# Layers 1 to 3 of a four-layer cross-attention kernel: new step times, eight tiles under way, another order rule

**Profile.** How to read it: one execution, slowest core, us unless ns; L and a number is a source line. 1 busy time by engine, 2 the same in 40 slices (tenths; PEclk the granted TensorE clock), 3 DMA queues, 4 the chain that set the end, 5 groups by cost and what they waited for, 6 DMA issues and landing times.

```text
span 1792.8 us, 29445 instructions
## 1 busy us (share of the span) xinstructions
PE 1544.7 (86%) x11159; PEld 1400.9 (78%) x11160; DVE 715.5 (40%) x1436; ACT 544.2 (30%) x995; POOL 626.5 (35%) x995
## 2 busy tenths in 40 slices
PE   7789878982999999599879899988469999999994
PEld 6577757871999999488778888867359999999993
DVE  2457335733111112556655766655421111111113
ACT  3213122210222221254455455543112222222220
POOL 2011101016444442633543544353134444444440
PEclk9799988995999999699887999997579999999997
DMA  9210011026877653100000000000032402142004
GB/s 333 81 47 4 11 52 47 1 83 234 306 259 258 224 191 99 36 1 1 7 7 4 5 7 7 1 7 7 6 153 93 153 29 70 45 162 94 21 18 146
DMA packets 84690, 148.35 MB, mean 83 GB/s; under 512 B 32250, under 2 KB 67519, under 8 KB 77570
## 3 DMA queue, kind: packets, MB, share of 16 engines
q0 software_dynamic: 32256, 98.11, 15.7%
q1 hardware_dynamic: 52354, 49.15, 8.4%
HBM read 237.19 MB, written 32.15 MB: 150 GB/s over the span
## 4 chain that ended last, share of the span: by engine, by line
PE 69%; DVE 12%; POOL 7%; DMA 5%; issue 4%; ACT 3%; DVEq 0%; SPq 0%; POOLq 0%; ACTq 0%
PE banks L2044 16%; PE banks L1757 13%; PE banks L2053 7%; PE banks L1765 6%; PE banks L1924 5%; POOL xn L835 3%; PE banks L1748 3%; PE banks L1910 2%; PE banks L1884 2%; PE banks L1942 2%; PE banks L1866 1%; PE banks L1897 1%; POOL rstd L834 1%; DVE mx L1192 1%; PE banks L1973 1%
## 5 line engine op out<-in xcount | busy, mean ns | idle before, releaser
L2044 PE MATMUL banks<-x_inT,w_in 128*128 128x128 f32 x2560 | 292.2, 277 | 0.4 <-DMA w_in<-w_in,load_now 0.2
L2044 PEld LDWEIGHTS banks<-x_inT,w_in 128*128 128x128 f32 x2560 | 288.9, 193 | 1.6 <-issue 0.5
L1757 PE MATMUL banks<-xnT,w_in 128*128 128x128 f32 x1536 | 175.2, 277 | 0.0
L1757 PEld LDWEIGHTS banks<-xnT,w_in 128*128 128x128 f32 x1536 | 173.5, 193 | 0.4
L1569 DVE TENSOR_TENSOR hid<-banks,act 128x512 f32<-128x512 f32 x80 | 55.4, 692 | 280.7 <-ACT act L1124 280.7
L897 ACT ACTIVATE xnT<-banks 128x256 f32<-128x256 f32 x208 | 74.5, 384 | 232.5 <-PE banks L1648 128.3
L2053 PE MATMUL banks<-w_out,hid 128*128 128x256 f32 x640 | 141.5, 379 | 0.0
L897 ACT ACTIVATE probsT<-banks 128x512 f32<-128x512 f32 (+4 forms) x210 | 99.3, 503 | 109.8 <-PE banks L1910 52.5
L2053 PEld LDWEIGHTS banks<-w_out,hid 128*128 128x128 f32 x640 | 120.2, 190 | 15.4
L1924 PE MATMUL banks<-v_bd,probsT 128*128 128x51 f32 x960 | 127.8, 294 | 4.4 <-ACT probsT L897 4.2
L1924 PEld LDWEIGHTS banks<-v_bd,probsT 128*128 128x128 f32 x960 | 125.3, 212 | 7.8 <-issue 4.1
(11 more groups left out here) (265 smaller groups left out, 2647.1 us busy)
## 6 DMA issues: line engine op xcount, KB each, us to landing
sorted_dram<-zeros SPq DMA_DIRECT2D x6, 1024.0 KB, 10.2
xn<-sorted_dram SPq DMA_DIRECT2D x48, 128.0 KB, 4.5
y_dram<-qT SPq DMA_DIRECT2D x48, 128.0 KB, 1.7
xn_dram<-xn POOLq DMA_DIRECT2D x32, 128.0 KB, 2.0
rows<-y_dram SPq DMA_DIRECT2D x8, 512.0 KB, 6.9
rel_dram<-rel_q SPq DMA_DIRECT2D x2, 1632.0 KB, 6.2
band_dram<-rel_q SPq DMA_DIRECT2D x2, 1264.0 KB, 4.4
x_all<-x SPq DMA_DIRECT2D x2, 1024.0 KB, 9.5
```

What stands on the lines that cost most here:

```text
L1757: last = mm(ps[s][:, a, f * P:f * P + P], w[:, kc, f * P:f * P + P], xnT[s][:, kc, :], start=kc == 0, stop=kc == KC - 1)
L2044: last = mm(ps[2 * s + 1 - n][:, a, f * BLK:(f + 1) * BLK], w_in3[s][:, a, kc, at:at + P], x_inT[s][:, kc, :], start=kc == 0, stop=kc == K ...
```

**Timings so far.**

| | before |
|---|---|
| time, median of 3 runs | 1798.33 us (1796.04 to 1808.05) |
| time of the profiled execution | 1794.45 us, span 1792.8 us |
| PE busy | 1544.7 us, 86% of the span |
| PE weight load busy | 1400.9 us, 78% |
| DVE busy | 715.5 us, 40% |
| ACT busy | 544.2 us, 30% |
| POOL busy | 626.5 us, 35% |
| mean granted clock of PE | 0.909 |

**Task.**

```python
x = x + _L0_xattn_ref(_layernorm(x), ctx, ...)        # 16 heads of 64, relative positions
x = x + _L0_ffn_ref(_layernorm(x), ...)               # 32 experts, top 1, and a shared expert
x = x + _L1_xattn_ref(_layernorm(x), ctx, ctx, ...)   # 16 heads of 16, causal, softmax over 77 keys
x = x + _L1_ffn_ref(_layernorm(x), ...)               # x@U1@V1+b1, gelu, @U2@V2+b2 (rank 64, width 1024)
x = x + _L2_xattn_ref(_layernorm(x), ctx, ctx, ...)   # as layer 1
x = x + _L2_ffn_ref(_layernorm(x), rhs)               # rows and columns rounded to int8 steps, 256 x 256 matmul
x = x + _L3_xattn_ref(_layernorm(x), ctx, ctx, mask, ...)  # as layer 1, masked keys instead of causal
x = x + _L3_ffn_ref(_layernorm(x), ...)               # 8 experts of width 1024, top 2
```

**Modification.** The step times in `steps2` are replaced by others. Eight tiles are under way instead of six. The scheduler still takes the step that can start first; among steps that could start at the same time it took the oldest tile, and now does so only as long as a tile has not begun, and after that takes the step with the longest chain of work still behind it. The eighth lane's buffers lie over buffers that only the building of keys and values uses, so its two memsets wait for that, and the order of those weights in memory is another. The semaphores of the lanes 4 to 7 are those of layer 0, used on.

```diff
@@ -131,7 +131,7 @@
 NT = B * TILES
 PLAN = {STEPS1: plan(STEPS1, ROUNDS)}
 
-FLOW2 = 6
+FLOW2 = 8
 WIDE, UNITS = 4, 5
 PADDED = NCH * P
 ROWS_T = P // 4
@@ -148,47 +148,47 @@
 
     for k in range(1, 7):
         l = (k + 1) // 2
-        stats = add(f"stats{k}", DV, 0.66, last)
-        norm = add(f"norm{k}", PO, 1.5, stats)
+        stats = add(f"stats{k}", DV, 0.68, last)
+        norm = add(f"norm{k}", PO, 2.2, stats)
         if k == 4:
-            quant = add("quant", DV, 2.4, norm)
-            turned = add("quantT", PE, 0.15, quant, takes=True)
+            quant = add("quant", DV, 2.2, norm)
+            turned = add("quantT", PE, 0.12, quant, takes=True)
             turned = add("quantTc", AC, 0.38, turned, empties="quantT")
-            y = add("qout", PE, 0.25, turned, takes=True)
-            last = add("qres", DV, 0.9, y, empties="qout")
+            y = add("qout", PE, 0.24, turned, takes=True)
+            last = add("qres", DV, 0.85, y, empties="qout")
             continue
-        turned = add(f"xT{k}", PE, 0.23, norm, takes=True)
+        turned = add(f"xT{k}", PE, 0.22, norm, takes=True)
         turned = add(f"xTc{k}", AC, 0.39, turned, empties=f"xT{k}")
         if k == 2:
             low = add("low", PE, 0.44, turned, takes=True)
             low = add("lowc", AC, 0.27, low, empties="low")
-            up = [add(f"up{h}", PE, 0.88, low, takes=True) for h in range(2)]
-            up = [add(f"gelu{h}", AC, 0.62, up[h], empties=f"up{h}") for h in range(2)]
-            low = add("low2", PE, 1.76, *up, takes=True)
+            up = [add(f"up{h}", PE, 0.89, low, takes=True) for h in range(2)]
+            up = [add(f"gelu{h}", AC, 0.6, up[h], empties=f"up{h}") for h in range(2)]
+            low = add("low2", PE, 1.8, *up, takes=True)
             low = add("low2c", AC, 0.27, low, empties="low2")
             y = add("fout", PE, 0.44, low, takes=True)
             last = add("fres", DV, 0.42, y, empties="fout")
         elif k == 6:
-            add("store", PO, 0.1, norm)
-            y = add("gate", PE, 0.15, turned, takes=True)
-            add("logits", DV, 0.16, y, empties="gate")
+            add("store", PO, 0.65, norm)
+            y = add("gate", PE, 0.4, turned, takes=True)
+            add("logits", DV, 0.17, y, empties="gate")
         else:
-            bias = add(f"bias{l}", PO, 0.8, norm) if l < 3 else None
-            q = add(f"q{l}", PE, 0.88, turned, takes=True)
-            q = add(f"qc{l}", AC, 0.6 if l < 3 else 0.39, q, empties=f"q{l}")
-            scores = add(f"s{l}", PE, 0.96, q, takes=True)
+            bias = add(f"bias{l}", PO, 0.73, norm) if l < 3 else None
+            q = add(f"q{l}", PE, 0.9, turned, takes=True)
+            q = add(f"qc{l}", AC, 0.64 if l < 3 else 0.39, q, empties=f"q{l}")
+            scores = add(f"s{l}", PE, 0.74, q, takes=True)
             soft = add(f"soft{l}", DV, 2.95 if l < 3 else 4.4, scores, empties=f"s{l}")
-            t = add(f"exp{l}", AC, 1.25, soft)
+            t = add(f"exp{l}", AC, 1.23, soft)
             turned = []
             for g in range(3):
-                t = add(f"t{l}_{g}", PE, (0.44, 0.44, 0.23)[g], t, takes=True)
+                t = add(f"t{l}_{g}", PE, (0.45, 0.45, 0.23)[g], t, takes=True)
                 turned.append(t)
             turned = [add(f"tc{l}_{g}", AC, (0.6, 0.6, 0.39)[g], t, empties=t) for g, t in enumerate(turned)]
-            av = add(f"av{l}", PE, 2.25, *turned, takes=True)
-            att = add(f"att{l}", DV, 0.72, av, empties=f"av{l}")
-            turned = add(f"oT{l}", PE, 0.23, att, takes=True)
+            av = add(f"av{l}", PE, 2.1, *turned, takes=True)
+            att = add(f"att{l}", DV, 0.75, av, empties=f"av{l}")
+            turned = add(f"oT{l}", PE, 0.22, att, takes=True)
             turned = add(f"oTc{l}", AC, 0.39, turned, empties=f"oT{l}")
-            y = add(f"out{l}", PE, 0.88, turned, takes=True)
+            y = add(f"out{l}", PE, 0.865, turned, takes=True)
             last = add(f"res{l}", DV, 0.42, y, bias, empties=f"out{l}")
     return found
 
@@ -232,8 +232,10 @@
                     start = max(start, units[0][0] + HOP2)
                 if engine == AC and name[:3] in ("exp", "gel") and name[:3] != loaded_table:
                     time += TABLE2
-                best = min(best or (9e9,), (start, tl, -rest[i], i, time, units[0][1] if units else None))
-        start, tl, _, i, time, unit = best
+                key = start, (tl if waiting else -rest[i])
+                if best is None or key < best[0]:
+                    best = key, start, tl, i, time, units[0][1] if units else None
+        _, start, tl, i, time, unit = best
         name, engine, _, _, takes, empties = steps[i]
         end = engine_free[engine] = done[tl][name] = start + time
         if engine == AC and name[:3] in ("exp", "gel"):
@@ -388,8 +390,8 @@
         offset[0] = phase_start
         ctx_rep = keep("ctx_rep", [P, KC, B, REPS * J])
         k_all = keep("k_all", [P, B, KC, len(LAYERS), J])
-        w2 = {(n, l): keep(f"{n}_{l}", [P, KC, D]) for l in LAYERS for n in ("wq", "wk", "wo")}
         wv2 = keep("wv2", [P, KC, len(LAYERS), D])
+        w2 = {(n, l): keep(f"{n}_{l}", [P, KC, D]) for n in ("wk", "wq", "wo") for l in LAYERS}
         bq2 = {l: keep(f"bq_{l}", [P, KC]) for l in (1, 2)}
         bk2 = {l: keep(f"bk_{l}", [P, KC]) for l in (1, 2)}
         bv2 = {l: keep(f"bv_{l}", [P, KC]) for l in (1, 2)}
@@ -412,6 +414,8 @@
         k_bd = keep("k_bd", [P, B, len(LAYERS), KC, 2 * J])
         v_bd = keep("v_bd", [P, B, NCH, len(LAYERS), SLOTS * VW])
         for s in range(STREAMS, FLOW2):
+            if s == FLOW2 - 1:
+                offset[0] = phase_start
             stats.append(keep(f"stats{s}", [P, 6]))
             mean_var.append(keep(f"mean_var{s}", [P, 2]))
             rstd.append(keep(f"rstd{s}", [P, 2]))
@@ -423,6 +427,7 @@
             qT.append(keep(f"qT{s}", [P, KC, P]))
             low_T.append(keep(f"low_T{s}", [P, P]))
             scale.append(keep(f"scale{s}", [P, 2]))
+        assert offset[0] <= phase_start + 4 * (KC * B * (REPS + len(LAYERS)) * J + len(LAYERS) * 2 * KC * D)
         offset[0] = moe_start
 
         w_in0 = [keep(f"w_in0{s}", [P, 2, KC, F0]) for s in range(STREAMS)]
@@ -521,12 +526,18 @@
         bank_full = [sem(f"bank_full{u}") for u in range(UNITS)]
         bank_free = [sem(f"bank_free{u}") for u in range(UNITS)]
         none = (0,) * len(PASSES)
-        aggr2, xn2, exp2, quantised2, biased2 = (
-            [*own, *(Count(sem(f"{name}{s}"), none) for s in range(STREAMS, FLOW2))] for name, own in (
-                ("aggr", [st.aggr for st in streams]), ("xn", [st.xn for st in streams]), ("p_exp", [st.p_exp for st in streams]),
-                ("fm", [st.fm for st in streams]), ("rstd", [st.rstd for st in streams])))
-        kept2 = [*(Count(st.xn_stored, none, 16 * ROUNDS * B) for st in streams),
-                 *(Count(sem(f"xn_stored{s}"), none) for s in range(STREAMS, FLOW2))]
+
+        def later(counts):
+
+            return [Count(c.sem, none, c.at(2, 0, 0)) for c in counts]
+
+        aggr2 = [st.aggr for st in streams] + later(st.s_ps for st in streams)
+        xn2 = [st.xn for st in streams] + later(st.p_sub for st in streams)
+        exp2 = [st.p_exp for st in streams] + later(st.pT_ps for st in streams)
+        quantised2 = [st.fm for st in streams] + later(st.pT for st in streams)
+        biased2 = [st.rstd for st in streams] + later(st.o for st in streams)
+        kept2 = [Count(st.xn_stored, none, 16 * ROUNDS * B) for st in streams]
+        kept2 += [Count(sem(f"xn_stored{s}"), none) for s in range(STREAMS, FLOW2)]
         spare_ready = sem("spare_ready")
 
         kq_ps, kq_sb = sem("kq_ps"), sem("kq_sb")
@@ -820,9 +831,11 @@
 
 
             for s in range(STREAMS, FLOW2):
+                if s == FLOW2 - 1:
+                    pool.wait_ge(rhs_sb, 1)
+                    pool.wait_ge(k_built, 1)
                 nc.gpsimd.memset(low_T[s][:], 1.0).then_inc(spare_ready, 1)
                 nc.gpsimd.memset(probs[s][:, HJ:], 0.0).then_inc(spare_ready, 1)
-            pool.wait_ge(rhs_sb, 1)
 
             def norm2(k):
                 def step(tl):
```

**Effect.** Faster: a run takes 4.1% less time than it did.

| | before | after |
|---|---|---|
| time, median of 4 runs | 1797.72 us | 1727.45 us (1721.15 to 1728.82) |
| ratio, 95% interval | 1 | 0.9591 (0.9547 to 0.9634) |
| profiled execution: time, span | 1794.45, 1792.8 us | 1728.34, 1726.7 us |
| PE busy | 1544.7 us | 1510.1 us |
| DVE, ACT, POOL busy | 715.5, 544.2, 626.5 us | 713.0, 546.5, 629.4 us |

The kernel is 70 us faster. (The ratio is estimated from all executions of both kernels and is not the quotient of the two medians.) Its first statistics of layer 1 now run at 749 us and its last gate ends before 1216 us: 467 us for layers 1 to 3, where it was 543 (741 to 1284). Layer 0, which is not changed, was 8 us later in this one execution; in the profiled executions of this document it ends anywhere from 737 to 749 us. So the 76 us of the stage are 66 us between the two profiled executions, and 70 us between the medians.

What follows compares the result with a forecast made beforehand. TensorE was taken to set the time of layers 1 to 3; 17 (middle idle) + 11 (clock) + 13 (tail) - 2 (head) = 39 us off 1798 gave 1759, rounded up to 1760 us, range 1732 to 1789.

Steps and rivals of the forecast that it cites:

- Half of the middle's idle time goes: Middle of layers 1 to 3: half of TensorE's 35.10 us idle time was to go, 17 us.
- The named wait: TensorE's transpose waiting for GpSimd's normalised tile, 14.7 us in 16 waits between 760 and 1180 us.
- The tail gives 13 us: Last 104 us: finishing the last tiles side by side was to take half of TensorE's 26.73 idle us.
- The head costs 2 us: Start of layer 1: first transposes wait for a memset after key building, and GpSimd norms eight tiles first; 2 us lost.
- The clock gives 11 us: Middle: matmuls at 110 ns would take 32 us less; a fuller TensorE was to get a third, 11 us.
- The way to the other side: Softmaxes bunch on VectorE, TensorE starves late, clock 0.75 for another 50 us: 1815 us; slower by over 1% had chance 0.08.

**Why the prediction was wrong, and in which step.**

The forecast was 1760 us with a range of 1732 to 1789; the kernel takes 1727.45 us. The direction and the places were right, and one term of the sum was far too small.

**The cause.** TensorE sets the pace of layers 1 to 3, and it got the same 3776 matmul records done in 467 us in place of 543. (Below, the head is the first 59 us of this stretch, the tail its last 104, the middle what lies between.) Of the 76 us, 34.8 are idle time gone and 41.2 are busy time gone, since its granted clock went from 0.87 to 0.95 of full speed. Three edits do this, measured by taking each back from the changed kernel: the new step times 32 us, the new rule for steps that could start at the same time 25 us, two more tiles under way 8.5 us. By the ratios to the kernel before they are 38, 34 and 15 us of 73, so they may overlap, and which of the first two is larger is not shown. The new step times come down nearly to one number: with only the normalisation on GpSimd planned at 1.5 us again, where its three instructions take 2.17 us, the kernel took 1755.73 us, 28 us more. TensorE then came to the transpose of a tile too early in its fixed order and stood still in front of it: 10.7 us in 13 waits of the middle, 0.9 us in one with the number mended. With only the new rule in the kernel before, that wait stayed at 14.2 us.

**Half of the middle's idle time goes, 17 us.** It was 24.7 us (35.10 to 10.42), or 22.6 us when stretches with the same matmuls are compared. The named wait, for the normalised tile, fell from 13.6 us to 0.9.

**The tail gives 13 us.** Its idle time fell by 12.1 us (26.73 to 14.64 in the last 104 us), and by 14.2 us for the same matmuls. The reason given, that the last tiles finish side by side, holds: their last eight gates come within 39 us, before within 181. With the old rule of order back alone it is 172 us again, and the last 104 us get 456 matmuls done at clock 0.70, against 700 at 0.85.

**The head costs 2 us.** TensorE idled 7.82 us in the first 59 us where it had idled 5.84. The size is right, the first of its two reasons is not: after the late memset GpSimd still stood idle 0.24 us for VectorE's first statistics, so the memset held nothing up. Whether the second one, GpSimd's eight tiles at the start, makes up the 2 us is not shown. The last of the memsets and GpSimd's first instruction of layer 1 behind it:

```profile
749.25 0.14 POOL L838 MEMSET probs<- 128x48 f32 x1
749.63 0.23 POOL L846 TENSOR_SCALAR rstd<-mean_var 128x1 f32<-128x1 f32 x1 [0.24 <-DVE mean_var L1475]
```

**The clock gives 11 us: the step that failed.** The matmuls got 41.2 us cheaper: about 25 us of it in the middle, 14 in the tail and 2 in the head. The idle terms together were forecast at 28 us and came to 34.8; the clock term misses by 30. The prediction took the price of the middle's slow clock rightly from the trace (32 us at 110 ns a matmul), then granted only a third of it, and gave none at all to the head and the tail, where the clock was lower still (0.86 and 0.75). But in the middle the clock was low because of the very gaps that the change removes; for the tail this was not tested. In the trace before, TensorE idles 2.03 us in front of a transpose, and eight matmul records soon behind it take 2.05 us; with dummy matmuls in that gap they take 1.13 us. The middle's clock went to 0.99, so nearly the whole price came back: 121 to 111 ns a matmul. The Trainium skill, "TensorE: Matmul & The Clock Gate", Part 1, says that the throttled state is the default and that activity releases it. The filled gap agrees: with activity of no use in it the granted clock stayed at 1.00, where it had been 0.60 and 0.55 in the 8 us behind.

**Cheaper matmuls are not a shorter stage by themselves.** Filling 13 gaps of the old order with dummy matmuls made the kernel's own matmuls 20 us cheaper, and the time fell by only 5 us (1789.75 us, ratio 0.9972). In the changed kernel the 41 us came together with fewer waits. How much of the changed kernel's gain would be left without the clock can't be had from these runs.

**The way to the other side did not come about.** Eight tiles in step were feared to pile softmaxes up on VectorE until TensorE starves late, at 1815 us. The last 104 us have 73.12 us of VectorE work against 50.31 before, and TensorE is still busier, 89.36 us against 77.27. One such spot is there, a stretch of 28 us in the tail, followed by a full one (from:to, length, busy us and instructions of TensorE, its weight loads, VectorE, ScalarE and GpSimd, granted clock, DMA share, GB/s):

```profile
1136.00:1164.00 28.00, 22.01 (x120) 18.21 (x123) 18.36 (x49) 6.07 (x13) 12.97 (x20) 0.63 0.00 1
1164.00:1204.00 40.00, 37.25 (x337) 33.43 (x332) 31.16 (x49) 19.12 (x38) 20.71 (x29) 1.00 0.06 21
```

The clock falls in it where TensorE waits for VectorE's residuals, until 1143.31 and 1145.55 us:

```profile
1143.31 1.01 PE L2011 MATMUL banks<-rhs_qT,x_qT 128*128 128x256 bf16 x4 [2.34 <-DVE x_all L1511]
1145.55 2.46 PE L1923 MATMUL banks<-ident,probs 128*128 128x128 f32 x10 [1.22 <-DVE x_all L1525]
1147.80 8.62 PE L1937 MATMUL banks<-v_bd,probsT 128*128 128x51 f32 x40
```

**What to carry to other kernels.**

Where a fixed order is planned from a table of step times, compare the table with the trace step by step, the engines that are not the bottleneck included: one GpSimd step planned at 1.5 us that takes 2.2 cost 28 us on top of 1727. When a change removes short waits of TensorE, count them twice, once as idle time and once as the matmuls behind them at the lower clock. Here the second was as large as the first, 41 us and 35. Adding busy work to hold the clock is no substitute for the better order: it brought 5 us where the whole change brought 70.

**What was not expected of the hardware.**

An idle gap of only 2 us, in a stretch where TensorE is over 90% busy, was followed by matmuls near half clock: 0.60 and 0.55 in the 8 us behind the gap that ends at 876.34 us (two shorter ones, of 0.56 and 0.35 us, follow it), and 1.00 again after that. The view by stretches of before:

```profile
872.00:876.00 4.00, 2.31 (x26) 1.69 (x18) 3.86 (x6) 0.38 (x1) 2.84 (x3) 1.00 0.00 0
876.00:880.00 4.00, 2.74 (x12) 2.47 (x13) 2.76 (x6) 2.90 (x3) 0.94 (x2) 0.60 0.00 0
880.00:884.00 4.00, 4.00 (x31) 3.38 (x31) 2.15 (x10) 1.82 (x4) 3.23 (x6) 0.55 0.09 35
884.00:888.00 4.00, 3.50 (x32) 3.27 (x30) 3.27 (x4) 2.17 (x4) 3.73 (x7) 1.00 0.00 0
```

Not every such gap does this. The one of 1.91 us that ends at 1014.45 us in the same kernel was followed by full clock:

```profile
1012.00:1016.00 4.00, 2.09 (x18) 1.84 (x19) 3.73 (x8) 0.83 (x3) 3.72 (x6) 1.00 0.01 2
1016.00:1020.00 4.00, 3.71 (x34) 3.47 (x33) 3.85 (x6) 3.52 (x8) 2.85 (x4) 1.00 0.00 0
```

Of the 16 gaps of 0.8 to 2.9 us between 800 and 1180 us, 6 had full clock in the 8 us behind them. What decides it is open here.

The last of the normalisation's three GpSimd instructions takes 1.24 us at its median and up to 2.5 us for a few of its 96 executions. What doubles it was not tried. The view of that line in the changed kernel (ns, least, median and most):

```profile
L848 POOL TENSOR_SCALAR xn<-x_all,mean_var,rstd x96: 1237/1242/2514, 750.6 to 1211.3; 128x256 f32<-128x256 f32 x96
```
